# Expert tiles inside the attention steps, retention in two halves, stand-in products

## Chip, cores and metric

One core of one Trainium2 chip. The time is that of one execution on the device, in microseconds; of several executions of the same kernel the median is given.

## What is computed

Input x is 8 sequences x 256 tokens x 128 features. Three blocks follow each other, each behind a layer norm and added to x: a feed-forward block (FFN block, weight 0.5), a retention block, and the FFN block again with the same weights. The reference, cut:

```python
x = x + 0.5 * ffn(layernorm(x), ...)
x = x + retention(layernorm(x), ...)
x = x + 0.5 * ffn(layernorm(x), ...)

def ffn(x):                       # H = 16 heads of 8, E = 8 experts, DFF = 512, top 2
    q, k, v = split(ln1(x) @ w_qkv + b_qkv)
    x = x + softmax(q @ k.T / sqrt(8)) @ v @ w_o + b_o
    h = ln2(x)
    gw = softmax(top2(h @ gate_w + gate_b))
    return x + sum_over_chosen_experts(gw * (relu(h @ W1[e] + b1[e]) @ W2[e] + b2[e]))

def retention(x):                 # 8 heads, 64 wide keys, 128 wide values
    q, k = rotary(x @ Wq.T), rotary(x @ Wk.T);  v, g = x @ Wv.T, x @ Wg.T
    o = groupnorm((q @ k.T / 8 * decay) @ v)
    return (o * silu(g)) @ Wo.T
```

## The kernel before

The 16 tiles of 128 tokens lie in four chunks of 512 tokens (`CT` = 4 tiles, two sequences). The program is one order of work written out by hand for each engine (TensorE `Pe...`, VectorE `Dve...`, ScalarE `Act...`, GpSimd `Pool...`, SyncE `Sp...`); `run` gives the stages to every engine in the same order, and semaphores tie the engines together. An engine takes its instructions in that order, so one that waits holds up all behind it.

**The order.** Four chunks of FFN attention (n = 0 to 3), all their expert tiles, retention over the four chunks, four chunks of FFN attention (n = 4 to 7), all their expert tiles.

**An attention chunk** is eight steps s (4 heads of one sequence each) and a `turn`. A step on TensorE (`PeFfn.steps`): the transposed row maxima (L1259), `scores` for the next step (L1183), `scores_t` (L1202), `values` (L1223), again `scores`, `scores_t`, then `out_t` (L1233) and `values`. VectorE takes the maxima (`biggest`, L632), adds them into the queries (`qm`, L657) and divides (`weigh`, L623 and L625); ScalarE takes the exponentials (L999) and copies the sum out (L979). Two pairs of PSUM banks alternate for the scores (`score_banks`). A turn holds the output projection, the residual, the second layer norm, the gate's logits, and in between the next chunk's projections (`query_key`), if the next chunk follows at once; otherwise the turn closes the series and stands alone.

**Expert tiles.** Two chunks (8 token tiles) are a group G. From the chosen experts each token gets two slots; a slot table (`DveFfn.route`, `PeMoe.ranks` L1322 and L1324, `DveMoe.slots` L777 to L799) sorts the 2048 rows by expert into `NTG` = 23 tiles of 128 rows. `PoolMoe.scatter` (L496) writes the rows to DRAM with 16 indirect DMAs of GpSimd, SyncE loads tile by tile, and the experts' 23 tiles are computed; SyncE stores them, `PoolMoe.gather` (L512) brings the rows back with 16 indirect DMAs, and `DveMoe.combine` (L830, L832) adds them to x. One tile on TensorE: transpose (L1335), `hidden` (8 instructions, L1343), `out` (8 instructions, L1353); on ScalarE the copy `hTe` (L1058) and four times `hid` (L1067); on VectorE the copy of the expert's weights `ws` (L812) and `osb` (L821). `hidden` of tile t+1 stands ahead of `out` of tile t; each uses two PSUM banks in turn. There are 46 tiles in a round, 92 in all.

**Retention** (`run_ret`): projections of the first sequence alone (`start_ret`, the pieces `FIRST`), then 16 steps per chunk (one head of one sequence, L1436 the scores), with the next sequence's projections between them after `PLAN`, four steps more for what lags (`LAG`), and the output projection `OUT` (L1387). In a step GpSimd has the group norm's root (L549, L552) and the gate (L559), and in some the product with cos (L540). Its memory overlaps with the experts' weights, which are loaded anew after it (`load_experts`).

Of the kernel before, what the change touches and what calls it, by code (L numbers as in the profile page):

```python
# [16 lines left out]
P = 128  # L17
SEQ = 256
D = 128
CT = 4  # L20
# [90 lines left out]
def build(nc, a, out):  # L111
# [6 lines left out]
    with ctx:  # L118
# [43 lines left out]
        rows = sb("rows", [P, NT, D])  # L162
        ws = sb("ws", [P, 3, WROW])
# [6 lines left out]
        osb = sb("osb", [P, 8, D])  # L170
        gw = sb("gw", [P, 2, NT])
# [47 lines left out]
        lg = sb("lg", [P, CT, E])  # L219
        top = sb("top", [P, CT, 8])  # L220
        tix = sb("tix", [P, CT, 8], U32)
        tif = sb("tif", [P, CT, 2])
        dv = sb("dv", [P, CT])
        ev = sb("ev", [P, CT])
        den = sb("den", [P, CT])
# [55 lines left out]
        def run_ffn(e, eng, rnd):  # L281
            n0 = rnd * NCH
            if rnd == 0:
                eng.pre(e, 0, 0)
            eng.head(e, n0)
            for c in range(NCH):
                eng.steps(e, n0 + c, c, c < NCH - 1)
                eng.turn(e, n0 + c, c, c < NCH - 1)

        def run(e, ffn, moe, ret):  # L290

            run_ffn(e, ffn, 0)
            moe.experts(e, 0)
            start_ret(e, ret)
            run_ret(e, ret)
            run_ffn(e, ffn, 1)
            moe.experts(e, 1)

        TILES = NG * NTG
# [4 lines left out]
        def score_banks(u):  # L304

            return slice(0, 2) if u % 2 == 0 else slice(6, 8)

        QK_BANK = (6, 7, 2, 3)
        HT_BANK, V_BANK = 0, 1
# [11 lines left out]
        def start_ret(e, eng):  # L321

            for p in FIRST:
                eng.piece(e, 0, 0, 0, p)

        def run_ret(e, eng):
            for c in range(NCH):
                eng.steps(e, c, range(2 * HR + (LAG if c == NCH - 1 else 0)), c > 0, c < NCH - 1)
            for p in OUT:
                eng.piece(e, 2 * NCH - 1, NCH - 1, 1, p)  # L330
# [20 lines left out]
        class SpMoe:  # L351
            @staticmethod
            def load(e, rnd, t):
                k, (g, j) = rnd * TILES + t, divmod(t, NTG)
                if j == 0:
                    e.wait_ge(m["scattered"].sem, m["scattered"](rnd * NG + g + 1, 0))
                if k >= 8:
                    e.wait_ge(m["xTp"].sem, k - 7)
                e.dma_start(xt[:, k % 8, :], xs_d[g][j * P:(j + 1) * P, :]).then_inc(xl[k % 8].sem, 16)

            @staticmethod
            def store(e, rnd, t):
                k, (g, j) = rnd * TILES + t, divmod(t, NTG)
                e.wait_ge(m["osb"].sem, k + 1)
                e.dma_start(os_d[g][j * P:(j + 1) * P, :], osb[:, k % 8, :]).then_inc(xo[k % 8].sem, 16)

            @staticmethod
            def experts(e, rnd):
                for t in range(TILES + 6):
                    if t < TILES:  # L370
                        SpMoe.load(e, rnd, t)
                    if t >= 6:
                        SpMoe.store(e, rnd, t - 6)
# [25 lines left out]
        def _(e):  # L399
# [23 lines left out]
            SpMoe.experts(e, 0)  # L423
            start_ret(e, SpRet)
            run_ret(e, SpRet)
            e.wait_ge(r["x_done"].sem, 2 * NCH)
            load_experts(e)
            SpMoe.experts(e, 1)
# [6 lines left out]
        class PoolFfn:  # L435
# [30 lines left out]
            def steps(e, n, c, ahead):  # L466
                if n == 0:
                    e.wait_ge(bob.sem, 1)
                e.wait_ge(f["xn"].sem, f["xn"](n, 4))
                e.tensor_tensor(xn[:], xn[:], bo_bc[:].unsqueeze(1).broadcast_to([P, CT, D]), ALU.add).then_inc(f["xnb"].sem, 1)  # L470
                if c == 3:
                    PoolMoe.scatter(e, n // NCH, 0, 1)
                if ahead:
                    PoolFfn.pre(e, n + 1, c + 1)
                if c == 2:
                    PoolMoe.scatter(e, n // NCH, 0, 0)

            @staticmethod
            def turn(e, n, c, head):
# [7 lines left out]
        class PoolMoe:  # L487
            @staticmethod
            def scatter(e, rnd, g, k):

                G = rnd * NG + g
                if G == 0 and k == 0:
                    e.wait_ge(ld["blank"], 16 * NG)
                e.wait_ge(m["sidx"].sem, m["sidx"](G, 1))
                for i in range(GT):
                    e.indirect_dma_start(xs_d[g], bass.IndirectOffsetOnAxis(ap=sidx[:, g, k, i:i + 1], axis=0),  # L496
                                         rows[:, GT * g + i, :], None).then_inc(m["scattered"].sem, 16)

            @staticmethod
            def gather(e, rnd, g):  # L500

                G = rnd * NG + g
                done = (G + 1) * NTG
                for q in range(8):
                    e.wait_ge(xo[q].sem, 16 * ((done - q + 7) // 8))
                if g == 0:
                    e.wait_ge(m["scattered"].sem, m["scattered"](G + 2, 0))
                else:
                    e.wait_ge(f["x_done"].sem, f["x_done"](rnd * NCH + GC, 0))
                for i in range(GT):  # L510
                    for k in range(2):
                        e.indirect_dma_start(rows[:, GT * k + i, :], None, os_d[g],  # L512
                                             bass.IndirectOffsetOnAxis(ap=sidx[:, g, k, i:i + 1], axis=0)).then_inc(gathered[i].sem, 16)

            @staticmethod
            def experts(e, rnd):
                PoolMoe.scatter(e, rnd, 1, 0)
                PoolMoe.scatter(e, rnd, 1, 1)
                PoolMoe.gather(e, rnd, 0)
                if rnd == 0:  # L520
                    PoolRet.norm(e, 0)
                PoolMoe.gather(e, rnd, 1)

        class PoolRet:
# [18 lines left out]
            def steps(e, c, steps, before, after):  # L543
# [17 lines left out]
                for u in steps:  # L561
# [31 lines left out]
        class DveFfn:  # L593
# [17 lines left out]
            def pack(e, n, i):  # L611

                e.wait_ge(f["hi"].sem, f["hi"](n, i + 1))
                e.scalar_tensor_tensor((kp if i % 2 else qp)[:, i // 2, :], ps[:, QK_BANK[i % 4], :], bqk[:, i % 2, i // 2:i // 2 + 1],
# [14 lines left out]
            def biggest(e, n, s, pr):  # L629
# [3 lines left out]
                                ps[:, score_banks(2 * s + pr), :].rearrange("p j (q k) -> p j q k", q=2), AX.X, ALU.max, negate=True).then_inc(f["smax"].sem, 1)  # L633

            @staticmethod
            def head(e, n):
# [9 lines left out]
                DveFfn.biggest(e, n, 0, 1)  # L646

            @staticmethod
            def steps(e, n, c, ahead):
                if n == 0:  # L650
                    e.wait_ge(ld["x"], 16)
                for s in range(8):
                    bb, g = divmod(s, GA)
                    if c and s == 0:
# [5 lines left out]
                    if c and s == 0:  # L660
# [4 lines left out]
                    if c and s == 1:  # L665
                        DveFfn.route(e, n - 1, c - 1)
                    if c == 2 and s == 3:
                        DveMoe.slots(e, n // NCH, 0)
                    if s < 7:
                        DveFfn.biggest(e, n, s + 1, 1)  # L670
                    if s == 1:
# [817 lines left out]
```

## Time and profile before

| | us |
|---|---|
| median of 3 executions | 1086.68 |
| lowest, highest | 1082.74, 1094.3 |
| the profiled execution | 1097.27 |
| its span, first to last instruction | 1095.3 |
| TensorE busy | 925.7 (85%) |
| weight loads busy | 653.1 (60%) |
| VectorE, ScalarE, GpSimd busy | 653.1, 503.0, 337.7 |

TensorE's mean granted clock was 0.832 of full speed. A line such as `L1343 PE MATMUL ps<-hTe,ws 128*128 128x128 f32 x8` reads: line 1343, TensorE, output and inputs, stationary and moving shape, eight instructions. PEld is the weight load. What stands in brackets is idle time before the instruction and what ended it.

### The profile page before, as it was taken

Reading aid. Unit: us, or ns where it says so; the run is one execution under the profiler, and the core shown is the slowest. Engines: PE = TensorE matmul, PEld = TensorE weight load, DVE = VectorE, ACT = ScalarE, POOL = GpSimd, SP = SyncE. Lnnn points to the kernel's source line nnn. Section 1 sums busy time; section 2 is a strip of 40 time slices with the busy share of each in tenths; the row PEclk is TensorE's granted clock in tenths of the full one; section 3 lists DMA queues with packets and bytes.
Section 4 is the critical chain, followed back from the end, with each engine's and each line's share of the span. In section 5 each row is a group of like instructions: output and inputs, shape, how many; then the busy total and the mean of one; then the engine's idle time right before and its main releaser. Section 6 shows DMA issues by size and latency. Waiting matters only on the chain.

```text
span 1095.3 us, 17432 instructions
## 1 busy us (share of the span) xinstructions
PE 925.7 (85%) x5814; PEld 653.1 (60%) x5814; DVE 653.1 (60%) x1642; ACT 503.0 (46%) x1074; POOL 337.7 (31%) x450
## 2 busy tenths in 40 slices
PE   5987889989699975899999986899987888879990
PEld 2444445444499963678877865544444444479980
DVE  3656654465445643888888865464556646545552
ACT  3453442344267741445555534344343343446760
POOL 2010100303024544566666665010010132106425
PEclk9686985577799986799999989788587786979995
DMA  8500000001023421111111100400000000003322
GB/s 298 204 1 0 1 1 1 20 1 37 1 63 94 109 77 34 25 40 40 40 40 39 40 1 1 173 1 1 1 1 1 1 20 10 28 25 98 90 74 77
DMA packets 50904, 49.49 MB, mean 45 GB/s; under 512 B 7424, under 2 KB 43904, under 8 KB 50560
## 3 DMA queue, kind: packets, MB, share of 16 engines
q1 hardware_dynamic: 46720, 39.98, 12.4%
q0 software_dynamic: 4096, 8.40, 2.7%
q8 instruction: 48, 0.79, 0.3%
q14 instruction: 40, 0.33, 0.1%
HBM read 25.67 MB, written 14.29 MB: 36 GB/s over the span
## 4 chain that ended last, share of the span: by engine, by line
PE 63%; DVE 20%; issue 7%; POOL 5%; ACT 3%; DMA 1%; DVEq 0%; POOLq 0%; ACTq 0%
PE ps L1223 13%; PE ps L1343 8%; PE ps L1353 7%; PE ps L1202 5%; DVE msp L632 4%; PE ps L1183 4%; PE ps L1157 3%; PE ps L1259 3%; PE ps L1410 3%; POOL rows L512 3%; PE ps L1436 2%; PE ps L1424 2%; DVE swap L878 2%; PE ps L1233 1%; DVE qm L657 1%
## 5 line engine op out<-in xcount | busy, mean ns | idle before, releaser
L999 ACT ACTIVATE pt<-ps 128x1024 f32<-128x1024 f32 x128 | 130.9, 1023 | 216.7 <-PE ps L1202 216.5
L632 DVE TENSOR_REDUCE msp<-ps 128x4 f32<-128x1024 f32 x128 | 156.5, 1223 | 68.8 <-PE ps L1183 68.1
L1223 PE MATMUL ps<-pt,vaug 128*32 128x256 f32 x1024 | 180.3, 485 | 0.0
L1067 ACT ACTIVATE hid<-ps,ws 128x128 f32<-128x128 f32 x368 | 104.9, 368 | 48.5 <-PE ps L1343 48.5
L1343 PE MATMUL ps<-hTe,ws 128*128 128x128 f32 x736 | 103.8, 286 | 5.5 <-DVE ws L812 3.7
L1353 PE MATMUL ps<-ws,hid 128*128 128x128 f32 x736 | 99.3, 279 | 0.7 <-ACT hid L1067 0.7
L1343 PEld LDWEIGHTS ps<-hTe,ws 128*128 128x128 f32 x736 | 93.3, 199 | 7.8 <-issue 4.8
L1223 PEld LDWEIGHTS ps<-pt,vaug 128*32 128x32 f32 x1024 | 59.9, 129 | 63.6 <-issue 43.3
L812 DVE COPY ws<-wpack 128x1156 f32 x92 | 71.8, 781 | 40.1 <-DVE osb L821 38.3
L1353 PEld LDWEIGHTS ps<-ws,hid 128*128 128x128 f32 x736 | 91.6, 196 | 1.1 <-ACT hid L1067 1.1
L496 POOL DMA_INDIRECT xs<-rows,sidx x64 | 67.3, 1051 | 70.8 <-DVE sidx L797 51.7
L1109 ACT ACTIVATE oh<-ps,ors 128x128 f32<-128x128 f32 x128 | 51.5, 454 | 80.3 <-DVE ors L919 79.0
L1202 PE MATMUL ps<-qm,kp 32*128 32x256 f32 x512 | 74.5, 374 | 15.9 <-ACT pt L999 8.8
L512 POOL DMA_INDIRECT rows<-os,sidx x64 | 64.6, 1010 | 70.3 <-DMA os<-osb 50.3
L1183 PE MATMUL ps<-kp,qp 32*128 32x256 f32 x512 | 81.2, 406 | 0.1
L1183 PEld LDWEIGHTS ps<-kp,qp 32*128 32x128 f32 x512 | 50.1, 241 | 46.8 <-issue 33.5
L1202 PEld LDWEIGHTS ps<-qm,kp 32*128 32x128 f32 x512 | 52.4, 241 | 35.1 <-issue 22.0
L657 DVE TENSOR_TENSOR qm<-ps,qp 128x256 fp32r<-128x256 f32 x64 | 27.2, 424 | 66.6 <-PE ps L1259 66.6
L470 POOL TENSOR_TENSOR xn<-xn,bo_bc 128x512 f32<-128x512 f32 x8 | 10.1, 1265 | 182.5 <-DVE xn L730 182.5
L971 ACT ACTIVATE hi<-ps,bql,mask 128x512 fp32r<-128x512 f32 x64 | 48.8, 776 | 34.7 <-PE ps L1157 23.9
L1259 PE MATMUL ps<-ident,msp 128*128 128x128 f32 x128 | 35.7, 373 | 30.4 <-DVE o_tm L625 16.9
L1436 PE MATMUL ps<-qr,kr 64*128 64x256 f32 x128 | 46.8, 447 | 12.2 <-DVE kr L884 12.2
(152 smaller groups left out, 1712.0 us busy)
## 6 DMA issues: line engine op xcount, KB each, us to landing
wpack<-in_wmoe SPq DMA_DIRECT2D x2, 4112.0 KB, 14.6
xt<-xs SPq DMA_DIRECT2D x92, 64.0 KB, 2.0
os<-osb SPq DMA_DIRECT2D x92, 64.0 KB, 1.6
swap<-qr SPq DMA_DIRECT2D x32, 128.0 KB
swap<-kr SPq DMA_DIRECT2D x32, 128.0 KB, 2.3
xs<-zrow SPq DMA_DIRECT2D x2, 1472.0 KB, 16.6
decay<-in_c_decay SPq DMA_DIRECT2D x1, 1536.0 KB, 10.2
rw_in<-in_rwvg SPq DMA_DIRECT2D x1, 1024.0 KB, 6.3
```

Of the source, the lines that this page charges most:

```text
L512: e.indirect_dma_start(rows[:, GT * k + i, :], None, os_d[g], bass.IndirectOffsetOnAxis(ap=sidx[:, g, k, i:i + 1], axis=0)).then_inc(gathe ...
L632: e.tensor_reduce(msp[:, s % 2, :, 64 * pr + AUG:64 * pr + AUG + 33:32].rearrange("p q j -> p j q"), ps[:, score_banks(2 * s + pr), :].rea ...
L812: e.tensor_copy(ws[:, k % 3, :].unsqueeze(1), wpack[:, bass.ds(x, 1), :]).then_inc(m["ws"].sem, 1)
L999: e.activation(pt[:, u % 2, :, :], ps[:, 2:4, :], ACT.Exp, scale=float(DK) ** -0.5).then_inc(f["pexp"].sem, 1)
L1067: e.activation(hid[:, t % 2, i, :], ps[:, t % 2, i * P:(i + 1) * P], ACT.Relu, bias=ws[:, k % 3, WB1 + i:WB1 + i + 1]).then_inc(m["hid"].s ...
L1183: last = e.matmul(bank[:, jj, q * SEQ:(q + 1) * SEQ], qp[j:j + 32, g, lo + q * P:lo + (q + 1) * P], kp[j:j + 32, g, lo:lo + SEQ], start=Tr ...
L1202: last = e.matmul(ps[:, 2 + jj, q * SEQ:(q + 1) * SEQ], kp[j:j + 32, g, lo + q * P:lo + (q + 1) * P], qm[j:j + 32, s % 2, :], start=True, ...
L1223: last = e.matmul(ps[32 * j:32 * j + 32, 4, 0:SEQ], vaug[:, 2 * bb + k, 4 * g + j, :], pt[:, u % 2, jj, k * SEQ:(k + 1) * SEQ], start=(k = ...
L1259: last = e.transpose(ps[:, 5, q * P:(q + 1) * P], msp[:, s % 2, q, :], ident[:])
L1343: last = e.matmul(ps[:, t % 2, i * P:(i + 1) * P], ws[:, k % 3, i * P:(i + 1) * P], hTe[:, t % 2, :], start=True, stop=True)
L1353: last = e.matmul(ps[:, 2 + t % 2, 0:D], hid[:, t % 2, i, :], ws[:, k % 3, WW2 + i * D:WW2 + (i + 1) * D], start=(i == 0), stop=(i == FT - 1))
L1436: e.matmul(ps[:, u % 2, 0:SEQ], qkr[1][j:j + DR, bb, hp, 0:P], qkr[0][j:j + DR, bb, hp, :], start=True, stop=True)
```

## The change

1. `run` has a new order: chunks 0 to 3; then twice (half 0, half 1): `between`, retention over two chunks, two chunks of attention (n = 4, 5, then 6, 7); then `finale`.
2. The tiles of group 0 run inside chunks 2 and 3, those of group 1 inside 4 and 5, and 28 of the 46 pieces of group 2 inside 6 and 7; a piece is a `hidden` or an `out`. The table `MIX` says how many stand at the two places of each step and the three of the turn. Groups 2 (rest) and 3 run alone in `finale`.
3. In these mixed chunks (`mixed`) the scores have one pair of banks, `hidden` has bank 6, `out` and the transpose share bank 7, and three chunks (`squeezed`: 3, 5, 7) project in fewer banks.
4. At places without a piece TensorE runs 6 or 4 products of 128x128 by 128x256 whose result nobody reads (`keep_clock`).
5. The rows of groups 1 and 2 are scattered one indirect DMA per step in the first 16 retention steps of each half; those of group 3 in `finale`. The gathered rows have a buffer of their own (`back`). The next chunk's statistics move from retention steps 2, 3, 5 to steps 6, 7, 9.

```diff
+        def run(e, ffn, moe, ret):
 
+            ffn.pre(e, 0, 0)
+            ffn.head(e, 0)
+            for n in range(NCH):
+                ffn.steps(e, n)
+                ffn.turn(e, n)
+            for half in range(2):
+                moe.between(e, half)
+                run_ret(e, ret, GC * half)
+                for n in range(NCH + GC * half, NCH + GC * half + GC):
+                    if n == NCH + GC * half:
+                        ffn.head(e, n)
+                    ffn.steps(e, n)
+                    ffn.turn(e, n)
+            moe.finale(e)
...
+        MIX = {
+            2: ((0, 0), (0, 0), (0, 0), (0, 0), (0, 0), (0, 0), (1, 2), (2, 2), (2, 2, 2)),
+            3: ((3, 2), (3, 2), (3, 2), (3, 2), (2, 2), (2, 2), (2, 2), (1, 0), (0, 0, 0)),
+            4: ((0, 0), (0, 0), (0, 0), (2, 2), (2, 2), (2, 2), (2, 1), (2, 1), (2, 2, 2)),
+            5: ((2, 1), (2, 1), (2, 1), (2, 1), (2, 1), (2, 1), (2, 1), (1, 0), (0, 0, 0)),
+            6: ((0, 0), (0, 0), (0, 0), (1, 1), (1, 1), (1, 1), (1, 1), (1, 1), (1, 1, 1)),
+            7: ((1, 1), (1, 0), (1, 0), (1, 0), (1, 0), (1, 0), (1, 0), (1, 0), (2, 2, 2)),
+        }
...
+        def tile_of(q):
+
+            if q == 0:
+                return 0, None
+            if q == PIECES - 1:
+                return None, NTG - 1
+            return ((q + 1) // 2, None) if q % 2 else (None, q // 2 - 1)
...
-        def start_ret(e, eng):
-
+        def run_ret(e, eng, c0):
             for p in FIRST:
-                eng.piece(e, 0, 0, 0, p)
+                eng.piece(e, 2 * c0, c0, 0, p)
+            for c in range(c0, c0 + GC):
+                eng.steps(e, c, range(2 * HR + (LAG if c > c0 else 0)), c > c0, c == c0)
             for p in OUT:
-                eng.piece(e, 2 * NCH - 1, NCH - 1, 1, p)
+                eng.piece(e, 2 * (c0 + GC) - 1, c0 + GC - 1, 1, p)
...
+            def between(e, half):
+                PoolMoe.gather(e, half, range(CT))
+                PoolRet.norm(e, GC * half)
+                PoolMoe.gather(e, half, range(CT, GT))
+
+            @staticmethod
+            def finale(e):
+                PoolMoe.scatter(e, 3, range(2 * GT))
+                PoolMoe.gather(e, 2, range(GT))
+                PoolMoe.gather(e, 3, range(GT))
...
                     planned(e, PoolRet, c, u, 1, before, after)
+                    if after:
+                        PoolMoe.scatter(e, c // GC + 1, (u,))
                     if u == 3 and after:
                         PoolRet.norm(e, c + 1)
-                    if u == 3 and not after:
-                        PoolFfn.pre(e, NCH, 0)
+                    if u == 7 and not after:
+                        PoolFfn.pre(e, NCH + c - 1, c - 1)
...
+            def between(e, half):
+                DveFfn.route(e, NCH - 1 + GC * half)
+                DveMoe.slots(e, half + 1)
+                for i in range(CT):
+                    DveMoe.combine(e, half, i)
+                DveRet.stats(e, GC * half)
+                DveRet.rows(e, GC * half)
...
+            def keep_clock(e, bank, many):
...
+                for _ in range(many):
+                    e.matmul(ps[:, bank, SEQ:2 * SEQ], kp[:, 0, 0:P], qp[:, 0, 0:SEQ], start=True, stop=True)
...
                     if s < 7:
                         PeFfn.scores(e, n, s + 1, 0)
-                    elif ahead:
+                    elif ahead(n):
                         PeFfn.head_t(e, n + 1)
+                    fill(e, PeMoe, n, one)
+                    if s and not len(one):
+                        PeFfn.keep_clock(e, 4, 6)
                     PeFfn.scores_t(e, n, s, 0)
...
+                    fill(e, PeMoe, n, two)
+                    if not len(two):
+                        PeFfn.keep_clock(e, 5, 4)
                     PeFfn.scores_t(e, n, s, 1)
...
+            def piece(e, G, q):
+                t, o = tile_of(q)
+                if t is not None:
+                    k = G * NTG + t
...
+                    e.wait_ge(m["xT"].sem, k + 1)
+                    e.wait_ge(m["ws"].sem, k + 1)
+                    if t and not alone(G, t):
+                        e.wait_ge(m["hid"].sem, FT * k)
+                    for i in range(FT):
+                        last = e.matmul(ps[:, hid_bank(G, t), i * P:(i + 1) * P], ws[:, k % 3, i * P:(i + 1) * P], hTe[:, k % 2, :], start=True, stop=True)
+                    last.then_inc(m["zps"].sem, 1)
+                    if not alone(G, t) and t + 1 < NTG:
+                        PeMoe.turned(e, G, t + 1)
+                if o is not None:
+                    k = G * NTG + o
+                    e.wait_ge(m["hid"].sem, FT * (k + 1))
+                    if not alone(G, o):
+                        e.wait_ge(m["xT"].sem, k + min(3, NTG - o))
+                        if o:
+                            e.wait_ge(m["osb"].sem, k)
...
+            def between(e, half):
+                PeMoe.ranks(e, half + 1)
+
+            @staticmethod
+            def finale(e):
+                e.wait_ge(f["lg"].sem, f["lg"](2 * NCH, 0))
+                for q in range(LEFT, PIECES):
+                    PeMoe.piece(e, 2, q)
+                    if q == LEFT + 4:
+                        PeMoe.ranks(e, 3)
+                for q in range(PIECES):
+                    PeMoe.piece(e, 3, q)
```

The first `between` and `finale` shown are GpSimd's, the second `between` VectorE's, the last two TensorE's. In `tile_of` a piece q is (tile of `hidden`, tile of `out`). ScalarE's piece is the four `hid` of its `hidden` and then the copy of the next transposed tile; its `fill` stands ahead of the exponential at each place.

## Rows read from the trace of the kernel before

**Rows 1.** The page's 40 slices: granted clock of TensorE, in tenths.

```profile
PEclk9686985577799986799999989788587786979995
```

**Rows 2.** Windows by stage: length, busy us (instructions) per engine, clock, DMA share, GB/s.

```profile
26.60:297.60 271.00, 234.52 (x1343) 126.37 (x1343) 155.49 (x377) 107.18 (x146) 34.64 (x49) 0.74 0.08 28
297.60:394.40 96.80, 93.94 (x801) 92.32 (x801) 55.25 (x138) 69.07 (x232) 34.68 (x32) 0.97 0.29 80
394.40:425.60 31.20, 13.24 (x55) 9.34 (x55) 14.09 (x26) 7.83 (x14) 22.25 (x22) 0.75 0.28 70
425.60:653.50 227.90, 212.01 (x1230) 174.28 (x1230) 179.87 (x491) 114.95 (x258) 138.43 (x201) 0.92 0.15 33
653.50:691.00 37.50, 28.04 (x175) 24.14 (x175) 16.66 (x56) 13.78 (x33) 17.25 (x32) 0.86 0.00 1
691.00:703.90 12.90, 9.64 (x38) 4.60 (x35) 8.42 (x11) 7.48 (x10) 0.00 (x0) 0.99 0.86 329
703.90:966.60 262.70, 225.23 (x1343) 121.21 (x1343) 151.83 (x368) 104.57 (x138) 34.51 (x49) 0.77 0.03 8
966.60:1066.60 100.00, 96.10 (x801) 94.04 (x801) 55.38 (x138) 69.20 (x232) 34.76 (x32) 0.95 0.28 78
1066.60:1095.30 28.70, 0.00 (x0) 0.00 (x0) 5.69 (x17) 0.00 (x0) 15.10 (x16) 0.54 0.27 75
```

**Rows 3.** Windows, same columns: a step, slow steps, headed turn, closing turn, eight retention steps.

```profile
113.54:118.27 4.73, 4.36 (x37) 2.35 (x37) 3.21 (x5) 2.42 (x3) 0.00 (x0) 1.00 0.01 3
158.16:215.96 57.80, 55.59 (x272) 29.99 (x274) 29.78 (x83) 17.41 (x23) 12.21 (x16) 0.50 0.03 10
134.69:158.16 23.47, 19.02 (x98) 10.79 (x99) 12.83 (x30) 11.23 (x16) 1.20 (x2) 0.91 0.00 1
278.13:297.60 19.47, 10.53 (x63) 6.97 (x63) 7.05 (x22) 4.18 (x6) 1.23 (x2) 0.73 0.01 1
495.29:526.13 30.84, 29.01 (x183) 24.23 (x182) 26.74 (x75) 16.83 (x39) 20.54 (x30) 1.00 0.15 35
```

**Rows 4.** Timeline, start and us: one expert tile in the first expert stage.

```profile
387.01 1.06 PE L1343 MATMUL ps<-hTe,ws 128*128 128x128 f32 x8
387.23 0.48 ACT L1058 ACTIVATE hTe<-ps,vec 128x128 f32<-128x128 f32 x1
...
388.92 1.07 PE L1343 MATMUL ps<-hTe,ws 128*128 128x128 f32 x8
...
389.82 1.06 PE L1353 MATMUL ps<-ws,hid 128*128 128x128 f32 x8
...
390.03 1.14 ACT L1067 ACTIVATE hid<-ps,ws 128x128 f32<-128x128 f32 x4 [0.42 <-PE ps L1343]
```

**Rows 5.** Timeline: products of 128x128 by 128x256 in a retention projection.

```profile
405.54 0.28 PE L1419 MATMUL ps<-zh,rwh 128*128 128x256 f32 x1
405.66 0.28 PE L1419 MATMUL ps<-zh,rwl 128*128 128x256 f32 x1
```

**Rows 6.** Timeline: one scatter DMA on GpSimd.

```profile
321.80 0.96 POOL L496 DMA_INDIRECT xs<-rows,sidx  x1 [0.31 <-issue]
```

**Rows 7.** Timeline: slot table and combination.

```profile
177.31 3.62 PE L1324 MATMUL ps<-taken,sums 128*128 128x72 f32 x16
...
315.70 0.22 DVE L777 TENSOR_TENSOR over<-rank,route 128x64 f32<-128x64 f32 x1
...
318.03 0.17 DVE L799 CAST eidx<-eidf 1x23 uint32<-1x23 f32 x1
...
386.71 0.35 DVE L830 SCALAR_TENSOR_TENSOR x_sb<-rows,gw,x_sb 128x128 f32<-128x128 f32 x1
```

**Rows 8.** Timeline: from the first retention rows to the first retention scores.

```profile
397.50 1.15 DVE L864 TENSOR_SCALAR z<-x_sb,mv,r 128x128 f32<-128x128 f32 x4 [1.74 <-POOL r L532]
...
418.25 2.49 POOL L540 TENSOR_TENSOR qr<-qr,cos 128x512 f32<-128x512 f32 x2
...
425.59 1.22 PE L1436 MATMUL ps<-qr,kr 64*128 64x256 f32 x2 [12.17 <-DVE kr L884]
```

More of the change, by code:

```diff
@@ new lines, in build, with mixed, ahead, spots @@
+        PIECES = 2 * NTG
+        MIX = {
[6 rows of a table added]
+        }
+        BEGIN = {2: 6, 4: 3, 6: 3}
+        LEFT = sum(sum(x) for n in (6, 7) for x in MIX[n])
+        def mixed(n):
+            return n >= GC
+        def ahead(n):
+            return n in (0, 1, 2, 4, 6)
+        def spots(n, place):
+            plan = [x for k in range(GC * (n // GC), n + 1) for x in MIX.get(k, ((0, 0),) * 8 + ((0, 0, 0),))[:9 if k < n else place]]
+            first = sum(map(sum, plan))
+            out = []
+            for many in MIX.get(n, ((0, 0),) * 8 + ((0, 0, 0),))[place]:
+                out.append(range(first, first + many))
+                first += many
+            return out
@@ new lines, in fill, with alone, hid_bank @@
+        def fill(e, eng, n, pieces):
+            for q in pieces:
+                eng.piece(e, n // GC - 1, q)
+        def tile_of(q):
[4 more added lines that the diff above has]
+            return ((q + 1) // 2, None) if q % 2 else (None, q // 2 - 1)
+        def alone(G, t):
+            return G == 3 or (G == 2 and 2 * t - 1 > LEFT)
+        def hid_bank(G, t):
+            return t % 2 if alone(G, t) else 6
@@ L422, in _ @@
                 e.dma_start(xs_d[g].rearrange("(j p) d -> p j d", p=P), zrow[:].unsqueeze(1).broadcast_to([P, NTG, D])).then_inc(ld["blank"], 16)
[L423 to L428, printed above, removed]
+            for half in range(2):
+                SpMoe.group(e, half)
+                run_ret(e, SpRet, GC * half)
+                e.wait_ge(r["x_done"].sem, 2 * GC * (half + 1))
+                load_experts(e)
+            SpMoe.group(e, 2)
+            SpMoe.group(e, 3)
             for c in range(NCH):
@@ L659, in steps @@
                         DveFfn.biggest(e, n, s + 1, 0)
-                    if c and s == 0:
+                    fill(e, DveMoe, n, one)
+                    if ahead(n - 1) and s == 0:
                         DveFfn.choose(e, n - 1)
@@ L693, in turn @@
             @staticmethod
-            def turn(e, n, c, head):
+            def turn(e, n):
+                c, head, tight = n % NCH, ahead(n), squeezed(n + 1)
+                one, two, three = spots(n, 8)
                 def pack(*groups):
@@ L700, in turn @@
                 x1c = x1[:].rearrange("p t d -> p (t d)")
-                if not head:
-                    for t in range(3):
-                        DveMoe.stage(e, n // NCH, t)
                 DveFfn.weigh(e, n, 7)
+                fill(e, DveMoe, n, one)
                 pack(2, 3)
@@ L710, in turn @@
                 norm_stats(e, n, lambda t: x1[:, t, :], st2, mv2, f["stat2"])
-                if head:
+                if head and not tight:
                     DveFfn.biggest(e, n + 1, 0, 0)
+                fill(e, DveMoe, n, two)
                 pack(4)
@@ L1001, in steps @@
                 for s in range(8):
-                    if ahead and s == 7:
+                    one, two = spots(n, s)
+                    if ahead(n) and s == 7:
                         ActFfn.head_t(e, n + 1)
+                    fill(e, ActMoe, n, one)
                     grown(2 * s)
@@ L1028, in turn @@
             @staticmethod
-            def turn(e, n, c, head):
+            def turn(e, n):
+                head = ahead(n)
+                one, two, three = spots(n, 8)
                 def query_key(*groups):
@@ L1300, in turn @@
                 last.then_inc(f["x1p"].sem, 1)
-                if head:
+                if head and not tight:
                     PeFfn.scores(e, n + 1, 0, 0)
+                fill(e, PeMoe, n, two)
                 query_key(5, 6)
@@ L1312, in turn @@
                 last.then_inc(f["lgp"].sem, 1)
-                if head:
+                if tight:
+                    PeFfn.scores(e, n + 1, 0, 0)
+                elif head and not mixed(n + 1):
                     PeFfn.scores(e, n + 1, 0, 1)
```

458 lines of the change are left out of this document (240 added, 218 removed).

## The prediction

> **What bounds the kernel now.** I read the clock per slice first, then the windows by stage, then single steps and tiles in the timeline. The clock row [rows 1] has digits of 5 to 7 again and again in the first 11 and the last 15 slices, the attention stages, and mostly 8 and 9 between: TensorE runs at 1.2 GHz for much of attention and at 2.4 GHz in the expert stages. The windows [rows 2] give the stages: attention 271.0 and 262.7 us at a mean clock of 0.74 and 0.77, experts 96.8 and 100.0 us at 0.97 and 0.95, retention 31.2 + 227.9 + 37.5 us, its first product only after the 31.2; the head of the second attention series 12.9, the last gathers 28.7. What is not listed, the start, is 1095.3 minus these = 26.6 us.
>
> An attention step at full clock takes 4.73 us, with TensorE busy for 4.36 [rows 3]. At half clock TensorE is all but never idle (55.6 of 57.8 us) and a step takes some 7.5. A headed turn, counted from the start of the last step to the next chunk's first, is 23.5 us, with 19.0 busy; the closing turn is 19.5 with 10.5 busy. So TensorE bounds the steps, and its clock decides how long they are. All eight chunks at those values would take 6 x (7 x 4.73 + 23.5) + 2 x (7 x 4.73 + 19.5) = 445 us. They take 533.7: **89 us are lost, mostly to the low clock.** That is what the stand-ins and the dense tiles can win. An expert tile alone takes 388.92 - 387.01 = 1.91 us [rows 4], TensorE never idle: 0.955 us a piece.
>
> **Attention with tiles in it.** MIX holds 13 + 33 + 24 + 22 + 13 + 15 = 120 pieces, 60 tiles of the 92. TensorE's work is moved, not removed: alone or inside, each piece occupies it. What a tile can use inside is idle time, and a fast step has only 4.73 - 4.36 = 0.4 us of it.
> - Pieces: 120 x 0.955 = 114.6 us added to attention.
> - Stand-ins: the places without a piece give 74 + 74 + 54 + 4 + 24 + 4 + 24 + 28 = 286 products. The like in retention starts every 0.12 us at full clock [rows 5]: 34 us. From nothing (all in idle time) to 69 (all at half clock); I take 34 and set the idle time against it below.
> - A new wait. `hidden` is followed by the next tile's transpose, and `out` waits for its copy, which ScalarE makes behind four `hid`. Where a place begins with an odd piece, `hidden` and `out` stand back to back. In [rows 4] the `hidden` of 388.92 has left TensorE free at 389.9 (0.1 of transpose included); its four `hid` end at 391.17, the copy takes 0.48 (its row in the same group) and ends at 391.65, so `out` could start at 391.7: 1.8 us. Behind the waiting product stand `scores_t` and `values`, the step's own path. Counted by MIX: 6 places in chunk 2, 12 in chunk 3, 2 in 4, 3 in 5, none in 6 and 7: 23 x 1.8 = 41 us. Bounds: 0, if ScalarE came before, and 2.5 a place = 58, if it has an exponential in hand. 1.8 is the row's. Where a place begins with an even piece, attention products of about 2 us lie between, and the wait is hidden.
> - Idle time used: 64 steps x 0.5 (the 0.4 and the wait ahead of `scores_t`) = -32; three headed turns with 4.4 us idle, and 4 of the last closing turn, -17 [rows 3].
> - Fewer banks and later projections in chunks 3, 5, 7: 3 us each, +9 (0 to 15, nearest to the 1 us waits of the turns). Weight copies that leave the closing turns, -3.
> - Cold time left: the first steps behind each head or turn, 28 of the 89 us. Bounds 0 and 89; the expert stages hold the clock, so I stand near the low end.
>
> Sum: 445 + 28 + 115 + 41 + 34 - 32 - 17 + 9 - 3 = **620 us for 533.7, +86**.
>
> **Experts alone.** The two stages were 196.8 us. Left is `finale`. About 12 us in, the table of group 3 is there (five pieces at half clock, ranks 3.6 us cold, 2.5 us from L777 to L799 [rows 7], the route). GpSimd then issues 16 scatters, 0.96 + 0.31 us each [rows 6] = 20 us; landing, load, transpose about 5: the first tile of group 3 can start at 37. The 9 tiles of group 2 end at about 23, so TensorE stands idle for some 14 us, where the old order had 23 tiles to cover a scatter. Then 23 x 1.91 + 3 = 47: **84 us, -113**. Slower scatters shift it one for one; at 0, the stage would be 70.
>
> **Retention twice.** What was once is now paid twice.
> - `between`: TensorE has nothing to cover it. Route 2.2, ranks 3.6 and copy 0.5, table 2.5, four tiles combined 4 x 2 x 0.35 and gaps = 3, norm and rows 3: 15.4 us each [rows 7], **+31**, and the old 3.1 us from the experts' end to the rows (397.50) goes. Between 10, if the ranks are warm, and 20.
> - First rows to first scores was 425.59 - 397.50 = 28.1 us, since the product with cos began only at 418.25 behind 16 gathers on GpSimd [rows 8]; 8 gathers now stand ahead of it, 10 us less: 18.
> - Steps: 227.9 us for 7 sequences = 32.6 each; three a half = 97.7. One scatter per step in 16 steps is 20 us of GpSimd's time. In eight steps GpSimd is busy 20.5 of 30.8 us [rows 3], so the 10 us just fit; but the root and gate in the steps with cos stand on the path. I take 3.5 per eight steps (0 to 10, nearest to the steps where the slack is gone), +7, and 3 for a cold start shared by fewer. 108.
> - The last sequence and the drain, 37.5 [rows 2], in each half.
> - Sum 18 + 108 + 37.5 = 163.5, less rounding 163.2, twice 326.4, for 28.1 + 227.9 + 37.5 = 293.5: **+33**. The head of 12.9 comes once more: **+13**.
>
> **The sum against the profiled span.** 26.6 + 620.1 + 30.8 + 326.4 + 25.8 + 84.3 + 28.7 = 1142.7, for 1095.3; +2.0 around the span = 1144.7, for 1097.27. The median of the runs is 1086.68, a factor of 0.9903: **1134 us**, 4% slower.
>
> A rule speaks for the change. The Trainium skill (Perfetto Trace Analysis, Optimization Strategy) says that where the most contended engine changes between regimes, interleaving them can help; the same page (Identifying the Most-Contended Engine) wants TensorE's room read from weight loads, not from matmul time. By it the sum would be rival A's. By rows, weight loads are busy 2.35 of 4.73 us in a step and 92 of 97 in the expert stage.
>
> **Rivals.**
> - **A, the other side: the tiles' weight loads use free time of the steps** (what those two sections would lead one to expect). Weight loads are free 4.73 - 2.35 = 2.4 us per step [rows 3]; 36 steps have pieces: 86 us of the tiles' 115 would vanish, and the time is (1142.7 - 86 + 2) x 0.9903 = 1049 us. It decides from 46 us on, a tile price of 1.1 for 1.91. For: the load share. Against: each tile product needs a load of its own, and in [rows 3] the products of a step fill 4.36 us one behind the other, so there is no place for another. Chance 0.17.
> - **B, the waits cost nothing and the clock is won whole**: ScalarE is ahead, and half of the 28 cold us go. 1144.7 - 41 - 14 = 1090, x 0.9903 = 1079 us; with one of the two 1093 to 1120. For: ScalarE is busy only 2.42 of 4.73 us. Against: it cannot start `hid` before `hidden` ends. Chance 0.17.
> - **C, the clock falls in the mixed steps**: idle waits of 1.8 us twice a step are what the turns look like, behind which the clock was low. A quarter of the 36 steps at half clock, 7.5 us each, +68: 1201 us. Against: the expert stages hold the full clock. Chance 0.10.
> - That the stand-ins don't hold the clock in chunks 0 and 1 is a part of it: they cost 18 us there at half clock on top of steps of 7.5.
>
> **How the numbers follow.** Forecast 0.56, A 0.17, B 0.17, C 0.10. The range reaches down to 1060, where most of A is left out, and up to 1178, where most of C is. A measurement can tell about 1% from no change, 1075.8 to 1097.5 us. Faster by more: A but for its weak end, a little of B and of the forecast, 0.20. Within: B mostly, 0.16. Slower: 0.64.
>
> **What would show it.** Chunk 3, from first step to logits, 100 us for 59.5, with idle ahead of `out` named ScalarE `hTe`; chunks 0 and 1 within 4 us of before, at a clock above 0.85; steps with even pieces at 4.2 us plus 0.955 a piece; a hole of 14 us in `finale` that ends on a DMA of `xt`; retention about 163 us twice; GpSimd near full in the steps with cos. Wrong I'd be if mixed steps cost under 0.6 us a piece (A), if the waits ahead of `out` are near nothing (B), or if the clock in chunks 3 and 5 is under 0.9 (C).

## The result and the profile after

The changed kernel takes **1242.34 us** (median of 10 runs, 1232.62 to 1252.77), the kernel before 1090.16 in the same series (10 runs): a ratio of 1.139, 95% interval 1.1339 to 1.1441. Slower, as forecast, but by 152 us, not 47. Here and below medians are of all timed executions, while ratios, each against the kernel before in the same series, leave out executions over 1.5% above the fastest of their kernel, so that they are not quotients of the medians. The profiled execution has a span of 1236.1 us where the sum had 1142.7.

Clock per slice and windows by stage, kernel after (columns as in [rows 1, 2]); the stages are: start, chunks 0 to 3, `between` with the first projections, retention with its drain and the next head, chunks 4 and 5, the same two again, chunks 6 and 7, `finale` with the tail:

```profile
PEclk9998968788996788977599897779877679799795
```

```profile
0.00:25.95 25.95, 12.35 (x38) 6.24 (x39) 10.45 (x23) 8.97 (x12) 6.05 (x17) 1.00 0.85 296
25.95:95.19 69.24, 63.04 (x415) 37.67 (x415) 41.73 (x88) 30.13 (x44) 5.48 (x10) 0.92 0.26 88
95.19:163.21 68.02, 61.31 (x414) 36.65 (x414) 40.26 (x100) 27.88 (x37) 5.48 (x10) 0.95 0.01 1
163.21:275.77 112.56, 92.31 (x524) 60.25 (x525) 50.69 (x127) 38.98 (x74) 22.05 (x26) 0.77 0.07 21
275.77:383.00 107.23, 79.97 (x587) 57.90 (x587) 45.55 (x108) 43.86 (x106) 6.42 (x7) 0.93 0.07 19
383.00:420.07 37.07, 17.96 (x73) 13.91 (x73) 20.63 (x66) 8.27 (x16) 20.02 (x20) 0.68 0.19 54
420.07:579.40 159.33, 135.45 (x710) 108.33 (x710) 100.63 (x277) 69.28 (x148) 94.54 (x132) 0.84 0.17 53
579.40:686.31 106.91, 94.01 (x570) 62.08 (x571) 51.79 (x105) 46.52 (x102) 6.04 (x10) 0.79 0.09 24
686.31:766.80 80.49, 66.93 (x493) 46.66 (x493) 39.82 (x98) 34.36 (x76) 6.33 (x7) 0.90 0.06 17
766.80:804.48 37.68, 17.60 (x75) 13.41 (x74) 21.72 (x66) 8.27 (x16) 20.52 (x20) 0.68 0.20 53
804.48:965.24 160.76, 136.36 (x711) 109.04 (x711) 101.06 (x277) 69.34 (x148) 94.64 (x132) 0.84 0.17 53
965.24:1055.34 90.10, 83.31 (x477) 52.12 (x477) 46.72 (x94) 38.09 (x72) 5.74 (x10) 0.75 0.08 21
1055.34:1123.00 67.66, 61.30 (x458) 41.59 (x458) 36.68 (x90) 30.70 (x64) 2.75 (x3) 0.94 0.05 13
1123.00:1236.10 113.10, 67.63 (x564) 65.11 (x563) 47.89 (x130) 47.86 (x160) 47.87 (x48) 0.83 0.26 73
```

Set against the prediction's sum, stage by stage:

| stage | predicted | measured |
|---|---|---|
| start | 26.6 | 25.95 |
| eight attention chunks | 620.1 | 702.2 |
| `between` and first projections, twice | 66.8 | 74.8 |
| retention, drain and head, twice | 316.2 | 320.1 |
| `finale` and tail | 113.0 | 113.1 |

All that is wrong by more than 8 us stands in one line: **attention, +82**. The clock row and the windows show where to look. The first chunk of each pair (112.56, 106.91, 90.10 us) has a clock of 0.75 to 0.79; the second of each (0.90 to 0.94) is hardly colder than chunks 0 and 1, yet chunk 3 is 107 us long.

Windows of single steps, kernel after (columns as in [rows 3]): a step of chunk 1 with ten stand-ins; one of chunk 4, cold (at a low granted clock); a five-piece step of chunk 3:

```profile
119.69:125.71 6.02, 6.02 (x49) 3.69 (x47) 3.31 (x5) 2.42 (x3) 0.00 (x0) 1.00 0.00 0
587.43:598.00 10.57, 10.57 (x48) 6.00 (x48) 4.33 (x10) 2.43 (x3) 1.27 (x1) 0.50 0.01 2
290.16:304.63 14.47, 10.05 (x80) 7.28 (x81) 7.34 (x16) 5.92 (x14) 0.89 (x1) 1.00 0.10 28
```

The first is the step of 4.73 us with ten stand-ins: 1.29 us more, 0.129 each. The second is the cold step of 7.5 us [rows 3] with them: 3.1 us more, 0.31 each, and TensorE never idle at a clock of 0.50. In the third TensorE idles for 4.4 of 14.47 us at the full clock: twice 1.52 and once 1.38 us. The timeline of that step, kernel after (start, us, engine, line), its first wait:

```profile
291.48 1.06 PE L1506 MATMUL ps<-hTe,ws 128*128 128x128 f32 x8
292.38 0.27 PE L1490 MATMUL ps<-ident,xt 128*128 128x128 f32 x1
...
292.58 1.14 ACT L1184 ACTIVATE hid<-ps,ws 128x128 f32<-128x128 f32 x4 [1.91 <-PE ps L1506]
293.59 0.47 ACT L1168 ACTIVATE hTe<-ps,vec 128x128 f32<-128x128 f32 x1
...
294.17 1.13 PE L1520 MATMUL ps<-ws,hid 128*128 128x128 f32 x8 [1.52 <-ACT hid L1184]
```

It is the wait of the prediction: `hidden` at 291.48, the next tile's transpose, four `hid` and the copy on ScalarE until 294.06, `out` at 294.17. It cost 1.52 us, not 1.8. The releaser is named as `hid`, though that was done at 293.7: the copy behind it (L1168), for which `out` waits too, ended last. This place holds three pieces, `out`, `hidden`, `out`: the wait stands wherever an `out` follows a `hidden` at once, not only where a place begins with an odd piece.

### The profile page after: what moved, and what is told of

Same layout as the page of the kernel before. It is cut to its first block, busy times and chain, and to the rows that moved or that the text cites. A ratio compares the mean times of both kernels' runs of the same rounds, so it can differ in the third digit from the quotient of the medians.

```text
span 1236.1 us, 17994 instructions
## 1 busy us (share of the span) xinstructions
PE 989.5 (80%) x6100; PEld 711.0 (58%) x6100; DVE 655.6 (53%) x1642; ACT 502.5 (41%) x1074; POOL 343.9 (28%) x450
## 4 chain that ended last, share of the span: by engine, by line
PE 57%; DVE 16%; POOL 10%; issue 9%; ACT 5%; DMA 1%; DVEq 0%; POOLq 0%; ACTq 0%; SPq 0%
PE ps L1352 10%; PE ps L1506 7%; PE ps L1520 7%; PE ps L1312 5%; PE ps L1331 4%; PE ps L1388 4%; POOL xs L563 3%; PE ps L1284 3%; DVE msp L702 3%; PE ps L1580 3%; ACT hid L1184 2%; PE ps L1400 2%; PE ps L1608 2%; PE ps L1555 2%; POOL ors L620 2%
## 5 line engine op out<-in xcount | busy, mean ns | idle before, releaser
L1352 PE MATMUL ps<-pt,vaug 128*32 128x256 f32 x1024 | 154.5, 428 | 1.2 <-ACT pt L1100 1.2
L1520 PE MATMUL ps<-ws,hid 128*128 128x128 f32 x736 | 106.0, 289 | 36.2 <-ACT hid L1184 33.6
L1506 PE MATMUL ps<-hTe,ws 128*128 128x128 f32 x736 | 110.3, 297 | 3.8 <-ACT hTe L1168 3.0
L1506 PEld LDWEIGHTS ps<-hTe,ws 128*128 128x128 f32 x736 | 98.3, 207 | 11.5 <-ACT hTe L1168 4.5
L1352 PEld LDWEIGHTS ps<-pt,vaug 128*32 128x32 f32 x1024 | 55.0, 118 | 53.9 <-issue 24.5
L1312 PE MATMUL ps<-kp,qp 32*128 32x256 f32 x512 | 75.3, 378 | 7.1 <-DVE msp L702 5.9
L913 DVE TENSOR_TENSOR osb<-ps,ws 128x128 f32<-128x128 f32 x92 | 26.7, 291 | 99.3 <-PE ps L1520 99.1
L577 POOL DMA_INDIRECT back<-os,sidx x64 | 62.4, 975 | 53.0 <-DMA os<-osb 32.7
L1312 PEld LDWEIGHTS ps<-kp,qp 32*128 32x128 f32 x512 | 45.7, 220 | 50.1 <-issue 39.5
L1388 PE MATMUL ps<-qp,kp 128*128 128x256 f32 x286 | 60.2, 348 | 0.0
```

The source lines that it names most:

```text
L1312: last = e.matmul(bank[:, jj, q * SEQ:(q + 1) * SEQ], qp[j:j + 32, g, lo + q * P:lo + (q + 1) * P], kp[j:j + 32, g, lo:lo + SEQ], start=Tr ...
L1352: last = e.matmul(ps[32 * j:32 * j + 32, 4, 0:SEQ], vaug[:, 2 * bb + k, 4 * g + j, :], pt[:, u % 2, jj, k * SEQ:(k + 1) * SEQ], start=(k = ...
L1388: e.matmul(ps[:, bank, SEQ:2 * SEQ], kp[:, 0, 0:P], qp[:, 0, 0:SEQ], start=True, stop=True)
L1506: last = e.matmul(ps[:, hid_bank(G, t), i * P:(i + 1) * P], ws[:, k % 3, i * P:(i + 1) * P], hTe[:, k % 2, :], start=True, stop=True)
L1520: last = e.matmul(out_at(G, o), hid[:, k % 2, i, :], ws[:, k % 3, WW2 + i * D:WW2 + (i + 1) * D], start=(i == 0), stop=(i == FT - 1))
```

## The experiments

Times are medians. The kernel before had a median of 1092.93 us in the series of the first, second and fifth experiment, 1095.56 in that of the third, fourth and sixth, 1097.21 in that of doses two and two, two without the turns, and one and one, and 1101.84 in that of the last two. Between series the ratios compare better than the medians. Windows and timelines are of one execution each.

**Stand-ins out of the changed kernel.** Both calls of `keep_clock` are removed.

```diff
-                    if s and not len(one):
-                        PeFfn.keep_clock(e, 4, 6)
...
-                    if not len(two):
-                        PeFfn.keep_clock(e, 5, 4)
```

> Changed kernel without its 286 stand-in products, all else as changed. My theory: the stand-ins lie on the path, since TensorE is busy through the whole step in the changed kernel (0.157 us each where the clock is granted, 0.27 where it is halved, some 53 us in all), and the clock that they win in the first two chunks is worth less than 20 us of it: the time falls by 30 to 45, to about 1205 us. Rival (the stand-ins hold the clock and so pay for themselves): attention falls back to the half clock, and the time is 1250 us or more.

Measured: 1206.94 us, ratio 1.1019 (1.0952 to 1.1087). 35 us less by the medians, 40 by the ratios (0.037 x 1090). 286 x 0.129 = 37 is what they cost at the full clock (0.129 each, not the 0.157 that I expected): what they won of the clock and what they cost more where cold about cancel out.

**Even starts.** Chunks 2 and 3 get another plan; stand-ins stay.

```diff
-            2: (..., (1, 2), (2, 2), (2, 2, 2)),
-            3: ((3, 2), (3, 2), (3, 2), (3, 2), (2, 2), (2, 2), (2, 2), (1, 0), (0, 0, 0)),
+            2: (..., (1, 1), (2, 2), (2, 2, 2)),
+            3: ((2, 2), (2, 2), (2, 2), (2, 2), (2, 2), (2, 2), (2, 2), (2, 2), (2, 0, 0)),
```

> Changed kernel with only the plan of chunks 2 and 3 altered so that every place of a step begins with an even piece, one whose output product is ready. My theory: each place that begins with an odd piece costs a wait of some 1.5 us that TensorE cannot fill; about 17 such waits go, and the time falls by 15 to 26 us, to 1216 to 1227. Rival (the waits are hidden by the order of the rest, the step being filled by products anyway): within 5 us of the changed kernel, 1237 to 1247.

Measured: 1204.43 us, 1.1012 (1.0951 to 1.1073). 38 us less, more than the 15 to 26. Windows of six steps of chunk 3, from its first maximum to the first one for s = 7, which is taken ahead of the pieces of s = 6; first the changed kernel, then this one, then one of its steps:

```profile
272.38:355.00 82.62, 61.77 (x455) 45.07 (x456) 39.40 (x84) 34.62 (x88) 1.26 (x1) 0.92 0.07 20
```

```profile
262.20:320.07 57.87, 54.12 (x421) 39.55 (x421) 36.97 (x81) 30.36 (x78) 1.27 (x1) 0.94 0.10 27
301.00:309.64 8.64, 8.64 (x72) 6.23 (x74) 5.27 (x9) 5.10 (x14) 0.00 (x0) 1.00 0.11 30
```

24.8 us go from these six steps. TensorE's idle time falls from 82.62 - 61.77 = 20.9 us to 57.87 - 54.12 = 3.8, so 17 us were waits, 13.5 of them ahead of `out` in the ten places that have the wait; 4 us are four pieces placed elsewhere, and the other 4 are busy time, in part a clock of 0.94 for 0.92. A step with four pieces is (8.64 - 4.73) / 4 = 0.98 us a piece, TensorE never idle. More came at the end of chunk 2: 8.3 us in its last step and turn (34.5 us from that step's `qm` to the next chunk's, for 42.8), where five places had begun odd, and 6.2 in the step before (9.49 us for 15.65), one of them a piece moved away.

**Tiles alone.** The split of retention stays; no tile lies in a chunk, no stand-ins. The slot table of group 0 also gets another PSUM bank and its copy a place half a step later.

```diff
-            return n >= GC
+            return False
...
             def between(e, half):
+                for q in range(PIECES):
+                    PeMoe.piece(e, half, q)
```

> Retention in two halves stays; the expert tiles of each group run by themselves again (23 tiles, four times), with no stand-ins. My theory: what this version loses against the kernel before is the second filling and draining of retention and the exposed stretches of scatter and gather between tiles and retention, together 85 to 115 us, and mixing itself is close to neutral: about 1195 us, within 15 us of the 1207 of the version that mixes without stand-ins. Rival (mixing is what is dear): 1165 us or less. Rival (mixing gains): more than 15 us above 1207.

Measured: 1197.63 us, 1.1019 (1.0857 to 1.118). By the ratios, of the 152 us 111 are the split and its exposed scatters and gathers, 40 the stand-ins, and mixing as the change does it, without stand-ins, is 0. By the medians it is 102, 35 and 9, with 5 us between the series. Mixing was neutral, within the noise.

**Both mends together.** Even starts in chunks 2 to 5, no stand-ins.

```diff
-            4: ((0, 0), (0, 0), (0, 0), (2, 2), (2, 2), (2, 2), (2, 1), (2, 1), (2, 2, 2)),
-            5: ((2, 1), (2, 1), (2, 1), (2, 1), (2, 1), (2, 1), (2, 1), (1, 0), (0, 0, 0)),
+            4: ((0, 0), (0, 0), (0, 0), (1, 1), (2, 2), (2, 2), (2, 2), (2, 2), (2, 2, 2)),
+            5: ((2, 2), (2, 2), (2, 2), (2, 2), (2, 2), (2, 0), (0, 0), (0, 0), (0, 0, 0)),
```

> Changed kernel without stand-ins and with every place of chunks 2 to 5 beginning with an even piece (46 pieces in chunks 2 and 3, 46 in chunks 4 and 5, as in the changed kernel). My theory: the even starts and the missing stand-ins add up, since they are on the path at different places: 1204 less 35 for the stand-ins and 5 to 8 for the odd places of chunks 4 and 5, about 1163 us. Rival (without stand-ins the clock falls in the mixed chunks too, as it did in parts of chunk 3): 1180 us or more.

Measured: 1161.79 us, 1.0671 (1.0488 to 1.0855). They add up. Against the tiles alone, in the same series, mixing now wins 36 us.

**Stand-ins alone in the kernel before**, at the change's dose.

```diff
+                    if s and not (c == 2 and s == 3):
+                        PeFfn.keep_clock(e, 4, 6)
                     PeFfn.scores_t(e, n, s, 0)
...
+                    PeFfn.keep_clock(e, 5, 4)
                     PeFfn.scores_t(e, n, s, 1)
```

> The kernel before with the stand-ins alone: six products ahead of the first half of each attention step but the first, four ahead of the second half. My theory: they fill idle time only in the slow part and cost about 0.16 us each at the full clock, some 600 products or 95 us, against about 60 to 90 us that the held clock gives back: 1085 to 1130 us, best single value 1100. Rival (holding the clock pays, as the change means it to): 1065 us or less. Rival (they do not hold it): 1150 us or more.

Measured: 1122.57 us, 1.0227 (1.0148 to 1.0307), clock 0.891 for 0.832. 580 products x 0.129 = 75 us were paid and 30 lost in all, so 45 came back: they raise the clock and still cost more than it brings. What is left cold is mostly the first steps of each chunk.

**Only where TensorE waits.** No stand-in in a plain step.

```diff
+                    if c and s == 0:
+                        PeFfn.keep_clock(e, 5, 12)
                     e.wait_ge(f["smax"].sem, f["smax"](n, 2 * s + 2))
...
+                    if s == 0:
+                        PeFfn.keep_clock(e, 5, 8)
                     PeFfn.scores_t(e, n, s, 1)
...
+                if head:
+                    PeFfn.keep_clock(e, 5, 20)
                 e.wait_ge(f["z2"].sem, f["z2"](n, 4))
```

> The kernel before with stand-ins only where TensorE waits anyway: 20 ahead of the transposes behind the second norm in each turn with a head (2.6 us idle), 12 ahead of the first step's transposes of the next chunk (1.8 us idle), 8 in the first step's wait for the exponential (1.1 us). None in the other steps. My theory: it is these idle stretches behind which the granted clock falls to the half, and the cold first steps of the chunks are their price; filled, they cost nothing and win 20 to 50 us: 1045 to 1075 us. Rival (the clock falls for another reason, or it falls all the same): 1085 to 1100 us.

Measured: 1079.54 us, 0.9789 (0.9705 to 0.9873). The eleven executions spread from 1057.69 to 1111.15, over both cases; the median lies between them, and the five that the ratio takes (1057.69 to 1073.44) in the theory's range. The profiled execution took 1099. Windows of the first four steps of chunk 1:

```profile
93.63:98.18 4.55, 3.97 (x36) 2.54 (x36) 3.94 (x17) 2.25 (x3) 0.00 (x0) 1.00 0.00 0
98.18:103.94 5.76, 4.36 (x38) 2.35 (x38) 4.92 (x15) 2.42 (x3) 0.89 (x1) 1.00 0.01 3
103.94:110.67 6.73, 6.55 (x38) 3.10 (x38) 3.22 (x5) 2.43 (x3) 0.37 (x1) 0.62 0.00 0
110.67:118.18 7.51, 7.51 (x38) 3.68 (x38) 3.22 (x6) 2.43 (x3) 0.00 (x0) 0.50 0.00 0
```

The first two steps are at the full clock now, as in all chunks that follow a filled turn; then it falls. TensorE is idle for 1.4 us of the second step, nearly all of it in one wait, of the next step's transposes for VectorE's division (`o_tm`):

```profile
103.49 0.41 PE L1266 MATMUL ps<-ident,msp 128*128 128x128 f32 x2 [1.22 <-DVE o_tm L625]
```

The same wait stands behind the two steps that hold the next chunk's norm. In this trace such a wait of 1.2 to 1.3 us comes twelve times inside the chunks at the full clock, and ten times the clock falls in the next step. The fill takes away the falls behind the turn; these are left.

**Doses on top.** The same places with two ahead of each half of a step, with one, and with one ahead of the first half alone; and two without the turns.

```diff
-                        PeFfn.keep_clock(e, 4, 6)
+                        PeFfn.keep_clock(e, 4, 1)
...
-                    PeFfn.keep_clock(e, 5, 4)
+                    PeFfn.keep_clock(e, 5, 1 if s else 8)
```

> The kernel before with the stand-ins of the idle turns (20, 12 and 8, as in the version that fills only the turns) and two ahead of each half of every other attention step, where the change has six and four. My theory: the plain step's 0.37 us of idle time is behind the later falls of the clock; about three stand-ins at 0.129 us fill it, the fourth costs 0.13 a step, 8 us in all, and nearly all of the 60 us that the cold steps cost come back: 1035 to 1060 us. Rival (it takes the dose of the change to hold the clock): 1075 us or more, with a clock of 0.5 in whole steps still.

Measured: 1081.13 us, 0.9865 (0.9806 to 0.9924). The time is the rival's, the mechanism is not: the clock holds nearly everywhere (0.904 to 0.926 in the executions; three whole steps of one chunk at 0.50 in the profiled one), but a step is 5.32 us: four cost 0.59, not 0.13.

> The kernel before with two stand-ins ahead of each half of every attention step and none in the turns. My theory: the clock still falls behind the idle turns, so that the first two steps of each chunk stay cold, at 8.5 us for the second, but no later step: 1060 to 1085 us, 15 to 30 above the version with the turns filled. Rival (the turns do not matter): the same as that version within 8 us.

Measured: 1135.14 us, 1.0365 (1.0296 to 1.0434). Worse than no stand-in at all; both cases of mine were wrong. The first half of the theory held, that the clock falls behind the idle turns; it then stays low for one to four steps more, at 9.29 us a step. Windows: the first step of chunk 1, and the three behind it:

```profile
92.67:98.46 5.79, 5.42 (x30) 2.91 (x30) 3.95 (x17) 2.25 (x3) 0.00 (x0) 0.50 0.00 0
98.46:126.34 27.88, 27.88 (x122) 14.15 (x122) 11.54 (x25) 7.29 (x9) 1.26 (x1) 0.50 0.00 1
```

> As the version with filled turns and two ahead of each half, but with one: 128 stand-ins less. My theory: the two of a step lie wholly in its idle time and cost nothing, but leave 0.1 us of it: 1030 to 1065 us if that holds the clock. Rival (not enough, the clock falls in the third or fourth step as with none): 1070 to 1085 us.

Measured: **1065.05 us, 0.9744 (0.967 to 0.9818)**, faster than both kernels. By its ratio it is not to be told from the version with the filled turns alone (0.9705 to 0.9873); by its executions, 1063.77 to 1075.07, it varies less. The first three steps of chunk 1, for those of the filled turns alone above:

```profile
102.94:107.50 4.56, 3.98 (x36) 2.54 (x36) 3.95 (x17) 2.26 (x3) 0.00 (x0) 1.00 0.02 4
107.50:113.33 5.83, 5.13 (x40) 2.76 (x41) 4.92 (x16) 2.42 (x3) 0.89 (x1) 1.00 0.00 0
113.33:118.40 5.07, 5.07 (x40) 2.75 (x40) 3.21 (x5) 2.42 (x3) 0.37 (x1) 1.00 0.00 0
```

Two stand-ins make the plain step 5.07 us, 0.34 more, though 0.37 us of it were idle. What they buy is the wait behind the second step, 0.70 us for 1.22:

```profile
112.88 0.41 PE L1266 MATMUL ps<-ident,msp 128*128 128x128 f32 x2 [0.70 <-DVE o_tm L625]
```

In the three versions with one or two ahead of each half, this wait comes 44 times inside the chunks at the full clock, with 0.57 to 0.88 us, and the clock falls behind none of them. Not the tenths of a plain step, as I had thought, but these waits stand ahead of the falls.

> The kernel before with the stand-ins of the idle turns and one ahead of the first half of each other step, none ahead of the second. My theory: a step costs 0.15 to 0.2 us more than without, 10 us in all, half of what one and one cost; if the clock still holds, 1050 to 1062 us; if it falls in the third or fourth step as with the turns filled alone, 1070 to 1085 us. Which of the two is open.

Measured: 1068.75 us, 0.9746 (0.9663 to 0.983). A step of 4.80 us, so this one costs 0.07, but the wait is 1.2 us again, and behind 4 of 13 such waits the clock falls (behind 4 of 8 in the kernel before), as it does behind two longer ones: chunks 0, 1, 2, 5, 6 and 7. A tie with the dose of one and one. No version filled just these waits and nothing else in the steps; what that would give is open.

**The same recipe in the changed kernel**, even starts included.

> The changed kernel with even starts in chunks 2 to 5, its stand-ins cut from six and four to one and one, and those of the idle turns added (20 ahead of the transposes behind the second norm in the turns of chunks 0 and 1, 12 ahead of the first step of chunks 1, 2, 3, 5 and 7, 8 in every first step). My theory: against the version with even starts and none (1162 us) it wins most of the cold steps of chunks 0, 1, 2, 4 and 6, about 30 to 40 us, and pays 10 for the stand-ins in steps without a piece: 1125 to 1145 us, still slower than the kernel before since the second retention round stays. Rival (in a mixed kernel the clock is set by something other than the turns): 1155 us or more.

Measured: 1177.74 us, 1.0633 (1.051 to 1.0756). My theory fell: it is not faster than the version with even starts and none (1.0671, 1161.79 us). In the profiled execution, the slowest of the four (1184.62), chunks 1, 2, 3 and 5 begin warm as meant, but chunk 4, behind a head, does not get its clock back for four steps, nor does chunk 6:

```profile
541.12:549.17 8.05, 7.40 (x36) 4.67 (x36) 2.88 (x4) 2.05 (x2) 0.00 (x0) 0.50 0.38 90
549.17:558.03 8.86, 8.86 (x40) 4.29 (x40) 4.23 (x9) 2.43 (x3) 1.26 (x1) 0.50 0.00 0
558.03:567.70 9.67, 9.67 (x43) 4.87 (x43) 5.51 (x8) 2.43 (x3) 0.00 (x0) 0.50 0.01 2
567.70:579.22 11.52, 10.97 (x53) 6.88 (x54) 3.22 (x7) 5.64 (x14) 0.00 (x0) 0.56 0.00 0
```

In the kernel before with one and one, chunk 4 was warm from its second step on, and chunk 0 cold for four steps more. What sets the moment at which the clock comes back is open.

## Why the prediction was wrong

The direction and four of the five stages were right, the attention sum was not. Two of its steps failed: that the stand-ins and dense tiles would win back 61 of the 89 us, and that 32 us of idle time would take up added work. For its parts, take the 56 distances between the `qm` additions inside the chunks: 351.3 us before, 485.1 after. Of the latter, 56 x 4.73 = 264.9 are plain steps, 87 pieces x 0.98 = 85, 254 stand-ins x 0.129 = 33, 19 the longer first steps (1.06 each) and those with the next chunk's norm (1.05 each), 22 us waits at the full clock, nearly all in chunks 3 and 5, and 61 what steps with a clock under 0.97 take beyond these.

- **"Cold time left: 28 of the 89."** This step failed most. Before, the same reckoning gives 63 us of cold, 8.5 of longer first steps and 12.6 of norm steps. The first steps are the clock's too: 5.79 us at 0.50, but 4.56 at 1.00 where the turn was filled. The norm steps are longer at the full clock, so 13 of my "lost, mostly to the low clock" had nothing to do with it. After, cold is 61: **nothing was won**. The windows show why: chunks 0 and 1 gained, but in chunks 2, 4 and 6 the first steps stay at half clock, and there a stand-in costs 0.31, 0.18 more than I count it; with 60 to 80 of them in such steps that is 11 to 14 of the 61 (an estimate). 61 + 19 for 28: +52.
- **"Idle time used: 64 x 0.5 = -32."** It was not there for the taking: 6.02 us and wholly busy with ten, 5.07 with two. The idle time goes, but the products grow by as much: in the step of four pieces TensorE is busy for 8.64 - 4.36 = 4.28 us more, 1.07 a piece for 0.955 alone. 0. In the turns the small terms held: -17 + 9 - 3 were forecast, -8 measured (702.2 - 485.1 = 217 us, for 180 of the floor, 32 of pieces, 4 of stand-ins, 9 of waits).
- **"A new wait, 23 x 1.8 = 41."** Right in mechanism (by MIX it is 22 places, one of them in chunk 4): 1.52 a place in the timeline, 22 us in steps and some 9 in the turn of chunk 2, 31; the idle time ahead of `out` in the trace adds up to 35. The even starts gave back 38, more than these waits alone.
- **Pieces** 0.98 for 0.955, **stand-ins** 0.129 for 0.12: +6.
- Together 52 + 32 - 10 + 6 + 3 = 83 of the 82 us.
- **Experts alone** -113: 113.1 us for 113.0, tail included; the hole of 14 us is there, 13.48, and ends on a DMA of `xt`. **Retention twice**: 74.8 + 320.1 for 66.8 + 316.2. By these windows the split cost 85 us; the version with tiles alone puts it at 102 to 111. There the gathers follow right on the tiles, which may be the difference; no run shows it.

**The rivals.** A is refuted: a piece has its full price wherever it lies, weight load included. B is refuted by the waits in the timeline. C named the right quantity, the clock, in the wrong place: mixed steps mostly hold the clock (8.64 us at 1.00), though with odd starts and no stand-ins four steps of chunk 3 ran at 0.66 to 0.89; the plain steps ahead of the mixed ones do not. That the stand-ins don't hold the clock was a line without a chance of its own. It deserved one: that part of the sum came from a belief about an effect no row of before showed.

The Trainium skill (TensorE: Matmul & The Clock Gate, HAM oscillation — how this bites in real kernels) ties a fall of the clock to TensorE's idle stretches. The traces agree in kind: with the turns filled the first two steps of a chunk are at 1.00, and the later falls stand behind idle waits of 1.2 us. These waits are shorter than the ones in the page's own example, of 3 to 5 us, and behind some of the same length no fall came.

## What to carry to other kernels

Filler instructions are not free where an engine is idle for tenths of a microsecond: time the first one, and put them first where the engine waits for a microsecond or more. To find these places, go back from each fall of the clock to the wait ahead of it; a step's total of idle time hides it. Before pricing a gain of clock, split the lost time into what the clock lost and what is longer anyway. When work is moved beside other work on the bounding engine, its full duration comes along, and the order inside the place, so that no product waits for its own predecessor's copy, is worth as much as the move.

## What the runs showed that was not expected

- A clock of 0.50 outlasts a wholly busy TensorE: 27.88 of 27.88 us in the version with two and unfilled turns, 10.57 of 10.57 in the changed kernel.
- Inside the chunks the clock fell behind many single waits of 1.2 to 1.4 us (10 of 12, 4 of 8, 4 of 13) and behind none of 44 waits of 0.57 to 0.88 us.
- The price of a stand-in depends on its place and on how many there are: 0.07 us for one in a plain step, 0.34 for two, 0.59 for four, 1.29 for ten.
- The same added products, two per half step, make the kernel 3.7% slower than before without the filled turns and 1.35% faster with them.
